# Reordering the work of the first three tiles in a fused two-layer adaptive-convolution and expert-FFN kernel

### Which function is being tuned?

```python
# layer 0: a 1x1 convolution whose weights are mixed for each sample by an MLP of cond
h   = gelu(gelu(cond @ W0 + b0) @ W1 + b1)
att = softmax(h @ W2 + b2)                                   # 128 x 8
y   = einsum('boi,bih->boh', einsum('bk,koi->boi', att, weight), x) + (att @ bias_k)[:, :, None]
top1 = argmax(y @ gate_w.T + expert_bias)                    # 4 experts of rank 8
x = x + y @ W_up.T + (lora_B[top1] @ (lora_A[top1] @ y))
# layer 1: a grouped convolution of 9 taps, a context term, and the best 2 of 8 experts of rank 16
c = conv1d(x, weight, pad=4, groups=4) + (cond @ c_weight.T + fside)[:, :, None]
p = renormalised_top2(softmax(c @ W_gate.T))
x = x + c @ W_base.T + b_base + sum_e p[e] * (B[e] @ (A[e] @ c))
```

### Which lines change?

Five moves, no work added or left out: the load of the tap weights goes from GpSimd's queue to ScalarE's, between b1 and b2; lora's low part goes ahead of tile 1's two mixing blocks, and the second of these to the place where the low part was; on VectorE y(2) goes ahead of b1's low part; on GpSimd, in step 1, the reordering of x(2) and y_lo(2) go ahead of the product for tile 4.

```diff
@@ -406,7 +406,6 @@
 
         @block.gpsimd
         def _(pool):
-            pool.dma_start(wconv_s[:], wconv.rearrange("o i k -> o (i k)")).then_inc(in_conv, 16)
             pool.memset(ident[:], 0.0).then_inc(ident_zero, 1)
             pool.wait_ge(ident_zero, 1)
             pool.affine_select(out=ident[:], in_=ident[:], compare_op=ALU.not_equal, fill=1.0, base=0,
@@ -492,7 +491,7 @@
                     for j in range(2):
                         pool.tensor_tensor(columns_of(x1b[:, 1 - par])[:, j], shifted(j), columns_of(bbase_s[:])[:, j],
                                            ALU.add).then_inc(x1b_done, 1)
-                if isinstance(i, int) and i + 3 < SOON:
+                if isinstance(i, int) and i != 1 and i + 3 < SOON:
                     make_prod(i + 3)
                 if once(i + 1):
                     if not once(i - 1):
@@ -507,6 +506,8 @@
                     pool.wait_ge(y32_done, i + 2)
                     pool.wait_ge(yhi_done, i + 2)
                     pool.tensor_tensor(y_lo[:], y32[:], y_hi[:], ALU.subtract).then_inc(ylo_done, 1)
+                if isinstance(i, int) and i == 1 and i + 3 < SOON:
+                    make_prod(i + 3)
 
             iterate(pool, body)
 
@@ -514,6 +515,7 @@
         def _(act):
             act.dma_start(b0_s[:], b0.rearrange("(p a) -> p a", a=1)).then_inc(in_mlp[0], 16)
             act.dma_start(b1_s[:], b1.rearrange("(p a) -> p a", a=1)).then_inc(in_mlp[1], 16)
+            act.dma_start(wconv_s[:], wconv.rearrange("o i k -> o (i k)")).then_inc(in_conv, 16)
             act.dma_start(b2_s[:], b2.partition_broadcast(P)).then_inc(in_mlp[2], 16)
             act.wait_ge(ident_ready, 1)
             act.activation(h1T[:, 0:1], ident[:, 0:1], ACT.Gelu).then_inc(table_loaded, 1)
@@ -776,8 +778,8 @@
                             .to_broadcast([P, GP, NP, CG])).then_inc(wctx_copied, 1)
             mix_sums(1, 0)
             mix_sums(1, 1)
+            low_part(LB_FILL)
             mix_blocks(1, 0)
-            mix_blocks(1, 1)
             dve.wait_ge(in_ebias, 16)
 
             def turned_low(t):
@@ -898,7 +900,7 @@
                 if once(i - 2):
                     turned_low(i - 2)
                 if isinstance(i, int) and i == 0:
-                    low_part(LB_FILL)
+                    mix_blocks(1, 1)
                 if isinstance(i, int) and i == 1:
                     mix_blocks(2, 0)
                     mix_blocks(2, 1)
@@ -934,12 +936,12 @@
                     for gp in range(GP):
                         dve.tensor_tensor(chunk_major(c_lo, gp), turned(i - 1, gp), chunk_major(c_hi, gp), ALU.subtract)\
                             .then_inc(clo_done, 1)
-                if isinstance(i, int) and i == 1:
-                    low_part(NF2 + 2)
                 if once(i - 2):
                     out_sum(i, par, 1)
                 if once(i + 1):
                     y_sum(i + 1)
+                if isinstance(i, int) and i == 1:
+                    low_part(NF2 + 2)
                 if isinstance(i, int) and i == 0:
                     low_part(NF1 + 1)
                 if isinstance(i, int) and i < 2:
```

### Where does the old version spend its time?

One profiled execution on the slowest core, in us unless ns is written; L12 is line 12 of the kernel. 1 busy time (PEld: TensorE's weight loads), 2 busy tenths in 40 slices (PEclk: granted clock), 3 DMA queues, 4 the chain that ended last, 5 costly groups with the idle time before them and its releaser, 6 DMA issues.

```text
span 361.1 us, 9178 instructions
## 1 busy us (share of the span) xinstructions
PE 349.1 (97%) x2607; PEld 342.5 (95%) x2607; DVE 240.7 (67%) x985; ACT 137.9 (38%) x413; POOL 198.3 (55%) x230
## 2 busy tenths in 40 slices
PE   4989899999999999999999999999999999999996
PEld 3877899999999999999999999999999999999985
DVE  5787886776666676766666676766666766666664
ACT  4465333434333334334332433343333343343431
POOL 5588554556654454566644454566544555666440
PEclk9999999999999999999999999999999999999999
DMA  7745559323334333333334333333333233232321
GB/s 149 210 124 126 107 141 183 86 72 81 88 88 88 63 64 73 78 74 87 88 88 88 59 58 81 75 79 88 88 88 79 59 64 78 74 85 59 61 60 60
DMA packets 54221, 31.91 MB, mean 88 GB/s; under 512 B 43628, under 2 KB 44444, under 8 KB 54208
## 3 DMA queue, kind: packets, MB, share of 16 engines
q1 hardware_dynamic: 39344, 27.42, 31.5%
q10 hardware_dynamic: 14560, 3.86, 7.4%
q0 software_dynamic: 304, 0.48, 0.6%
HBM read 14.28 MB, written 8.93 MB: 64 GB/s over the span
## 4 chain that ended last, share of the span: by engine, by line
PE 82%; DVE 2%; DMA 2%; issue 1%; POOL 1%; SPq 1%; ACT 0%; ACTq 0%; DVEq 0%; POOLq 0%
PE ps_base L1238 19%; PE ps_up L1026 16%; PE ps_base L1243 9%; PE ps_up L1031 8%; PE ps_mix L1088 7%; PE ps_mix L1048 6%; PE ps_conv L1048 6%; PE ps_base L1210 6%; PE ps_up L1073 2%; DMA xq<-x1s 2%; PE ps_turn L1057 1%; PE ps_turn L1065 1%; SPq L322 1%; PE ps_up L1102 1%; POOL y_lo L509 0%
## 5 line engine op out<-in xcount | busy, mean ns | idle before, releaser
L509 POOL TENSOR_TENSOR y_lo<-y,y_hi 128x512 fp32r<-128x512 f32 x30 | 38.7, 1291 | 113.8 <-ACT y_hi L571 113.8
L1238 PE MATMUL ps_base<-base_hi,c_hi 128*128 128x392 f32 (+1 forms) x248 | 75.7, 322 | 0.8 <-DVE ot L835 0.5
L1238 PE MATMUL ps_base<-base_lo,c_hi 128*128 128x392 f32 (+1 forms) x248 | 73.0, 311 | 0.0
L1026 PE MATMUL ps_up<-up_hi,y_hi 128*128 128x292 f32 (+1 forms) x248 | 68.9, 301 | 0.0
L1026 PE MATMUL ps_up<-up_lo,y_hi 128*128 128x292 f32 (+1 forms) x248 | 66.8, 290 | 0.0
L484 POOL TENSOR_TENSOR xq_lo<-xq,xq_hi 128x260 fp32r<-128x260 f32 x64 | 47.7, 746 | 23.6 <-ACT xq_hi L553 23.5
L493 POOL TENSOR_TENSOR x1b<-x1s,bbase_s 128x256 f32<-128x256 f32 x64 | 56.9, 915 | 0.0
L1238 PEld LDWEIGHTS ps_base<-base_hi,c_hi 128*128 128x128 f32 x248 | 46.7, 188 | 1.3 <-DVE ot L835 0.7
L1026 PEld LDWEIGHTS ps_up<-up_hi,y_hi 128*128 128x128 f32 x248 | 47.0, 190 | 0.8 <-ACT y_hi L571 0.8
L553 ACT ACTIVATE xq_hi<-xq 128x260 fp32r<-128x260 f32 x64 | 27.0, 422 | 53.8 <-DMA xq<-x1s 53.8
L571 ACT ACTIVATE y_hi<-y 128x512 fp32r<-128x512 f32 x32 | 20.2, 633 | 70.0 <-DVE y L709 70.0
(11 more groups left out here) (219 smaller groups left out, 685.2 us busy)
## 6 DMA issues: line engine op xcount, KB each, us to landing
xt<-in_x SPq DMA_DIRECT2D x32, 256.0 KB, 2.7
out_x<-ot SPq DMA_DIRECT2D x31, 256.0 KB, 2.0
xq<-x1s SPq DMA_DIRECT2D x158, 32.5 KB, 2.1
xq<-x1s ACTq DMA_DIRECT2D x96, 32.5 KB, 2.2
rows<-agg_rows SPq DMA_DIRECT2D x2, 597.0 KB, 4.6
wbase_raw<-in_L_ffn_W_base SPq DMA_DIRECT2D x2, 512.0 KB, 7.4
rows<-agg_rows SPq DMA_DIRECT2D x1, 598.0 KB, 4.8
wup_raw<-in_L_ffn_W_up ACTq DMA_DIRECT2D x2, 256.0 KB, 5.9
```

What stands on the lines that cost most here:

```text
L509: pool.tensor_tensor(y_lo[:], y32[:], y_hi[:], ALU.subtract).then_inc(ylo_done, 1)
L1026: pe.matmul(into, y_hi[:, k], w[:, k, cols], start=(k == 0 and w is up_hi), stop=False, skip_group_check=True)
L1238: pe.matmul(ps_base[:, j, 0:width], c_hi[:, q], w[:, q, j, 0:width], start=(q == 0 and w is base_hi), stop=False, skip_group_check=True)
```

### What were the times without the change?

| what | before |
|---|---|
| time, median of three runs (lowest to highest) | 362.41 us (362.24 to 362.56) |
| the profiled execution's own time, and its span | 362.85 us, 361.1 us |
| TensorE busy (PE), share of the span | 349.1 us, 97% |
| VectorE busy (DVE) | 240.7 us, 67% |
| GpSimd busy (POOL) | 198.3 us, 55% |
| ScalarE busy (ACT) | 137.9 us, 38% |
| share of TensorE on the chain that ended last | 82% |

### What was predicted before the run?

TensorE was taken as the limit from the second tile on, so only the first 45 us could gain: 0.6 + 0.85 + 0.1 = 1.55 us, from 362.4 to 360.8 us, range 360.1 to 361.7 us.

### Faster or slower?

Run time stayed within half a per cent, down by 0.43%.

| what | before | after |
|---|---|---|
| time, median of 8 runs each on one chip (lowest to highest) | 362.45 us (362.24 to 362.96) | 361.09 us (360.17 to 363.38) |
| ratio of the times, 95% interval | | 0.9957 (0.9939 to 0.9976) |
| the profiled execution's own time, and its span | 362.85 us, 361.1 us | 360.69 us, 358.9 us |

The account below looks back on a forecast made before the run.

Parts of the forecast that it names:

- TensorE as the limit: From the second tile TensorE is 97% busy; only the first 45 us can gain, and gains there shift the rest.
- Lora's low part, 0.6 us: TensorE's 0.94 us stop before tile 0's masked values turn: low part made ahead of tile 1's blocks gives 0.6 us.
- y_lo(2), 0.85 us net: TensorE's 0.99 us stop before y_lo(2) is used at 43.49 goes; 0.15 us goes back in the base product.
- both halves of the move: VectorE's y(2) ahead of b1's low part and GpSimd's y_lo(2) ahead of the product: together y_lo(2) done near 40.9.
- The start, 0.1 us: GpSimd loses a 0.65 us issue, identity earlier; taps may land no earlier: 0.1 us, between 0.5 gained and 0.5 lost.
- The sum: Whole kernel: 0.6 + 0.85 + 0.1 = 1.55 us gained, from 362.4 to 360.8 us.

### Why was the prediction right, and what it missed?

**The main cause.** The kernel became faster (362.45 to 361.09 us, ratio 0.9957, interval 0.9939 to 0.9976) because TensorE, which limits the whole run behind the first tiles, lost its stop of 0.99 us before tile 2's product with y_lo (GpSimd makes y_lo(2) ahead of a product that can wait), two thirds of its stop before tile 0's masked values (0.94 to 0.31 us; VectorE makes lora's low part while it would wait for the gate), and 0.42 us at the start (GpSimd makes the identity without an issue ahead of it). With only y(2) and y_lo(2) put back the stop was 0.98 us again and the time 361.56 us; with only lora's low part put back the other stop was 0.94 us again, at 361.24 us; with only the tap weights put back the first turn of weights came at 12.55 us again and not at 12.14, at 361.32 us. So in the traces each move gives what is put down to it. In time the three single losses, 0.47, 0.15 and 0.23 us, make 0.85 us of the 1.36; counted from the kernel before that ran beside these three (362.57 us) they are 0.35, 0.03 and 0.11 us. None is larger than its uncertainty, so the share of each move is shown by the traces and not by the times.

**TensorE as the limit.** That every early gain shifts the rest was right. TensorE was 1.98 us ahead at 44 us and 2.05 us ahead at 64 us, and the span ended 2.2 us earlier.

**Lora's low part, 0.6 us.** Right: 0.64 us between the product with y's high part and the turn of the masked values, which then wait for the gate on VectorE (0.31 us). The limit named in the prediction, that the masked values themselves end only about then, is what the trace after shows. It is not a fixed gain: in the run with the tap weights put back the gate waited 0.91 us for the experts' bias, which had been issued 1.7 us later, the stop was 0.85 us, and almost all of it was lost.

**y_lo(2), 0.85 us net.** The prediction took off 0.99 us of stop and gave back 0.15 us in the base product, whose second half waits for b1's low part. The size was right as far as TensorE's use of y_lo(2): 0.98 us net (TensorE's lead over the kernel before grew from 1.47 to 2.45 us), with 0.17 us lost in the base product. Two things were wrong around it.

First, the prediction gave the gain to both halves of the move. With VectorE's order put back and GpSimd's kept, TensorE still did not wait, and the kernel took 360.55 us; in the trace the half on VectorE buys nothing and costs the 0.15 us. The prediction's own numbers could have told: without it y(2) would have come only about 1 us later, and y_lo(2) still before TensorE asked. What the prediction also left out is ScalarE, which issues three pieces of x1(1) until 38.13 us and begins y's high part only at 38.17 us, though y(2) is there at 37.39 us. So y came 1.13 us earlier by VectorE's order (37.39 us against 38.52) and its high part only 0.38 us (38.17 against 38.55).

Second, the next wait was not looked for. TensorE reached tile 1's convolution earlier and waited there for the last pieces of x1(1) (tile 1 behind the first layer, moved in eight transfers of 32.5 KB), which ScalarE could read 3.0 us after their last issue and not 1.5 us as before; that gave back 0.47 us. What made them late stands in the packets that the DMA engines moved in the eight traces (us after the last issue of a piece; times marked us are from the span's start):

| kernel | 16 KB of instructions on queue 8, from and to | last packet of the pieces ends | ScalarE reads the pieces |
|---|---|---|---|
| before | none till 45.9 us | 1.17 | 1.52 |
| new | 0.63 to 1.71 | 2.05 | 3.02 |
| tap weights put back | none till 45.9 us | 1.17 | 1.52 |
| lora's low part put back | 0.63 to 1.97 | 2.16 | 3.13 |
| y(2) and y_lo(2) put back | 1.06 to 3.26 | 1.18 | 1.53 |
| bias rows' broadcast issued earlier | 0.65 to 2.07 | 2.30 | 3.23 |
| VectorE's order put back | none till 45.0 us | 1.19 | 1.55 |
| large transfers held till the pieces are in | none till 46.2 us | 1.17 | 1.55 |

The loss is therefore a draw of the profiled execution and no fixed price of the change. From tile 2's product with y_lo to the turn of its masked values TensorE took 2.99 to 3.22 us in the three late traces and 2.41 to 2.42 us in the three timely ones without the stop.

**The start, 0.1 us.** This term was mis-sized: 0.42 us. The 0.1 us was a middle between 0.5 us gained, from an identity 0.65 us earlier, and 0.5 us lost, from late tap weights. VectorE's list before:

```profile
2.75 0.29 DVE L658 TENSOR_REDUCE quad<-ident 128x4 f32<-128x128 f32 x1 [2.75 <-POOL ident L412]
...
4.07 0.21 DVE L715 COPY condT<-ps_mix 128x128 f32<-128x128 f32 x1
4.22 0.17 DVE L718 COPY taps<-wconv_s 32x72 f32<-32x72 f32 x1
```

After:

```profile
3.56 0.29 DVE L717 COPY condT<-ps_mix 128x128 f32<-128x128 f32 x1 [0.66 <-PE ps_mix L987]
4.03 0.19 DVE L720 COPY taps<-wconv_s 32x72 f32<-32x72 f32 x1 [0.18 <-DMA wconv_s<-in_L_cond_weight]
```

The identity came 1.23 us earlier (VectorE's first instruction on it at 1.52 us instead of 2.75), as GpSimd had also stood still for 0.85 us before the issue. But the gain ends where cond has been turned, at 3.56 us: 0.65 us would have brought VectorE there by 3.42 us and given as much. So the side of the gain was about right, and the loss it was averaged with did not come: VectorE waited only 0.18 us for the tap weights.

**The sum.** 1.55 us was forecast and 1.36 measured. The near match comes from errors of opposite sign: the start gave 0.32 us more, y_lo(2) 0.13 us more, and the convolution of tile 1 took back 0.47 us, which depends on when a transfer of instructions falls; that is luck. In the traces 0.42, 0.64 and 0.98 us less 0.47 us make 1.57 us. Of the 2.16 us between the two profiled executions 0.37 us is not the change's; it is TensorE's pace in the first 17 us.

### What carries over to other kernels?

When a stop is taken away, follow the engine to its next input and ask when that lands: here nearly half of the largest gain (0.47 of 0.98 us) was lost one product later, in the profiled execution. When a transfer lands late, list all that the DMA engines carried between its issue and its landing, transfers of instructions too, before blaming the neighbours in its queue. When two engines' lists both stand before a wait, try each half alone; only the list that is late is worth reordering, and the other half can cost. Before summing gains from two traces, line up start times of the same work and set aside what differs in stretches that the change does not touch.

### What did the runs show of the hardware?

TensorE's pace in the first 17 us differs between executions. One form of weight load took 333 ns and then 192 ns in the same group; the step came in the middle of the first mixing after, and near its end before. TensorE had been busy without a gap for several us by then. The views give the granted clock as 1.00 on either side of the step, but the first record of it in the trace, at the full level of 2.4 GHz, begins at 17.0 us before and at 15.8 us after, where the step lies (14.0 to 16.4 us in the other six traces). Ahead of it there is no record, so the page's nine tenths or more is not shown for the first slices; the level there is not recorded. From the first turn of W_up to the turn behind the first mixing the eight profiled executions took 4.13 to 4.89 us for the same work, part of the scatter between runs. The Trainium skill, in "TensorE: Matmul & The Clock Gate", Part 1 on the clock gate, says that the array starts at the lower clock and that the moment of the rise varies between runs; the durations here agree in kind, though the ratio is 1.7 and not 2.

A block of tile 3's mixing on VectorE (128x64) took 1.14 us beside y_lo(2) on GpSimd (38.95 to 40.25 us) and ended 0.1 us after it; its twin, just before, took 0.23 us. The Trainium skill, in "SBUF — State Buffer", section "Who interferes with whom", says that a VectorE instruction with two inputs in SBUF and a GpSimd instruction that reads SBUF hold one port pair in turn, so that the later one waits; the trace agrees.

A transfer of 16 KB of instructions on queue 8 (six in each execution) took 0.9 to 2.2 us in these traces. Where one began 0.6 us after the last issue of small transfers, eight of 128 packets of the last of these stood still until it ended, and that 32.5 KB transfer landed 3.6 to 3.8 us after its issue instead of 2.1 us.
